# Row maxima of an attention kernel: bf16 parts in 32-column strips in place of block-diagonal f32r operands

### What is the reference?

```python
q = _apply_rope(q, cos, sin)
k = _apply_rope(k, cos, sin)
scores = jnp.einsum('bhqd,bhkd->bhqk', q, k) / jnp.sqrt(hd)
scores = jnp.where(causal, scores, -jnp.inf)
attn = jax.nn.softmax(scores, axis=-1)
y = jnp.einsum('bhqk,bhkd->bhqd', attn, v)
ascores = jnp.einsum('bhqd,xhkd->bhqk', q, ak) / jnp.sqrt(C)
ascores = gating[0] * jax.nn.softmax(ascores, axis=-1)
y = y + jnp.einsum('bhqk,xhkd->bhqd', ascores, av)
return jnp.einsum('btc,oc->bto', y.transpose(0, 2, 1, 3).reshape(B, T, C), w_proj)
```

### What does the change do?

The block-diagonal f32r product stays for the first two groups only. From the third group on the maxima are taken from the same bf16 parts as the scores, without the 16 partitions of the maximum: four products a piece, each with 32 query columns of one head as weights, into the four 32-partition strips of the bank. The f32r keys are kept for the first operand only, and six of the eight block-diagonal query operands are no longer built. The key operand has three buffers; the first is loaded before the queries, and the second and third before the groups begin. The memsets of ones and of the value operand move behind the low parts of the weights on GpSimd. The steps of a group come in another order, with scores in pairs, and 50 in place of 72 warm-up products stand before the first norm's transposes.

```diff
-WARM = {"x0": 72, "router0": 12, "router1": 10}
-QBD_BUFS = 3
+WARM = {"x0": 50, "router0": 12, "router1": 10}
+OPENING = 2
+KST_BUFS = 3
...
 GROUP_STEPS = [
-    ("s", 0), ("m", 0), ("s", 1), ("m", 1), ("s", 2), ("pv", 0), ("m", 2), ("s", 3), ("pv", 1), ("tr", 0), ("yt", 0), ("s", 4), ("m", 3),
-    ("pv", 2), ("s", 5), ("m", 4), ("pv", 3), ("s", 6), ("m", 5), ("pv", 4), ("s", 7), ("m", 6), ("pv", 5), ("s", 8), ("m", 7), ("pv", 6),
-    ("s", 9), ("m", 8), ("pv", 7),
+    ("s", 0), ("s", 1), ("m", 0), ("pv", 0), ("m", 1), ("s", 2), ("s", 3), ("pv", 1), ("m", 2), ("pv", 2), ("tr", 0), ("yt", 0), ("s", 4), ("s", 5),
+    ("m", 3), ("pv", 3), ("m", 4), ("s", 6), ("pv", 4), ("m", 5), ("pv", 5), ("s", 7), ("s", 8), ("m", 6), ("pv", 6), ("m", 7), ("pv", 7),
+    ("s", 9), ("m", 8),
 ]
...
-        khr = sb("khr", [P, NT, T], F32R)
+        khr = sb("khr", [P, T], F32R)
...
             store_parts(0)
             store_parts(1)
+            load_keys(0)
             store_parts(2)
             load_queries()
+            store_parts(3)
 
             sp.wait_ge(S("adapter_k_full"), 1)
-            load_keys(0)
-            store_parts(3)
+            load_keys(1)
             store_parts(4)
 
             sp.wait_ge(S("value_full"), KB)
             sp.wait_ge(S("adapter_v_full"), 1)
-            load_keys(1)
+            load_keys(2)
 
             sp.wait_ge(S(f"k{KEYS.index(4)}_parts_st"), 16)
+            sp.wait_ge(S("max_full"), OPENING * NMB)
             load_weight(0)
...
-                if g in (1, 3):
-
-                    sp.wait_ge(S("score_full"), NSC * (g + 1))
-                    load_keys(g // 2 + 2)
+                if g == 1:
+
+                    sp.wait_ge(S("score_full"), NSC * 2)
+                    load_keys(3)
...
-            gp.memset(vb[:, 1:KB, :, HD:HD + 1], 1.0).then_inc(S("v_set"), 1)
-            gp.memset(vb[:, 0:KB, :, HD + 1:VW], 0.0).then_inc(S("v_set"), 1)
...
             gp.tensor_copy(xql[:], xl[:, :, SHARE - 1::SHARE]).then_inc(S("xq_low"), 1)
+            gp.memset(vb[:, 1:KB, :, HD:HD + 1], 1.0).then_inc(S("v_set"), 1)
+            gp.memset(vb[:, 0:KB, :, HD + 1:VW], 0.0).then_inc(S("v_set"), 1)
+            gp.wait_ge(S("xq_low"), 1)
+            gp.wait_ge(S("v_set"), 2)
+            set_ones(0)
+            gp.wait_ge(S("ones0_set"), 1)
             add_turn(0)
...
-            spread_queries(2)
+            set_ones(1)
+            gp.wait_ge(S("ones1_set"), 1)
...
             for g in range(NG):
-                if g + QBD_BUFS < NG:
-                    spread_queries(g + QBD_BUFS)
...
-                if u != QUERIES:
-                    act.copy(khr[:, KEYS.index(u)], turn[u % 3][:]).then_inc(S("key_high"), 1)
...
             high_part(0)
+            act.wait_ge(S(f"unit{QUERIES}_full"), 1)
+            act.copy(khr[:], turn[0][:]).then_inc(S("key_high"), 1)
...
+                if n == OPENING * NMB:
+                    pe.wait_ge(S("qst_ld"), 16 * len(TERMS))
+                if w == 0 and g >= OPENING and g % 2 == 0:
+                    pe.wait_ge(S(f"kst{a}_ld"), 16 * len(TERMS))
...
                 for qb, k0, nk in MAX_BANKS[w]:
-                    last = pe.matmul(out[:, col:col + nk * P], qbd[g % QBD_BUFS][:, qb].rearrange("p h q -> p (h q)"),
-                                     khr[:, a, P * k0:P * (k0 + nk)], start=True, stop=True)
+                    if g < OPENING:
+                        last = pe.matmul(out[:, col:col + nk * P], qbd[g][:, qb].rearrange("p h q -> p (h q)"),
+                                         khr[:, P * k0:P * (k0 + nk)], start=True, stop=True)
+                    else:
+                        for hh in range(HG):
+                            h = HG * (g % 2) + hh
+                            last = pe.matmul(out[QB * hh:QB * (hh + 1), col:col + nk * P], qst[0:KR, h, a, QB * qb:QB * (qb + 1)],
+                                             kst[a % KST_BUFS][0:KR, h, P * k0:P * (k0 + nk)], start=True, stop=True)
                     col += nk * P
```

More of the change, by code:

```diff
@@ L154 @@
 K1 = 1024
-KEPT = plan(8 * K1, ("khr", 16 * K1), ("qst", 16 * K1), ("vb", 32 * K1), ("kst1", 16 * K1), ("qr", 4 * K1),
-            ("y_all", 4 * K1), ("qbd0", 4 * K1), ("qbd1", 4 * K1), ("qbd2", 4 * K1))
+KEPT = plan(8 * K1, ("kst0", 16 * K1), ("qst", 16 * K1), ("vb", 32 * K1), ("kst2", 16 * K1), ("qr", 4 * K1),
+            ("y_all", 4 * K1), ("qbd0", 4 * K1), ("qbd1", 4 * K1), ("swap1", 4 * K1))
 plan(KEPT, ("xh", 16 * K1), ("xl", 16 * K1), ("xqh", 4 * K1), ("xql", 4 * K1), ("wqh", 8 * K1), ("wql", 8 * K1),
@@ L159 @@
      ("parts0", 6 * K1), ("ath", 1280), ("atl", 1280), ("akbd", 1280))
-PLAN["turn1"], PLAN["swap1"] = PLAN["y_all"], PLAN["qbd2"]
+PLAN["turn1"] = PLAN["y_all"]
 plan(PLAN["xqh"], ("turn2", 4 * K1), ("swap2", 4 * K1))
-plan(PLAN["wqh"], ("parts1", 6 * K1), ("parts2", 6 * K1))
-plan(PLAN["kst1"], ("wvh", 8 * K1), ("wvl", 8 * K1))
+plan(PLAN["wqh"], ("parts1", 6 * K1), ("parts2", 6 * K1), ("khr", 4 * K1))
+plan(PLAN["kst2"], ("wvh", 8 * K1), ("wvl", 8 * K1))
 plan(KEPT, ("pt0", 18 * K1), ("pt1", 18 * K1), ("yts0", K1), ("yts1", K1), ("ynew0", 512), ("ynew1", 512))
 PLAN["wph"], PLAN["wpl"] = PLAN["wqh"], PLAN["wql"]
-PLAN["kst0"] = PLAN["wkh"]
+PLAN["kst1"] = PLAN["wkh"]
 plan(PLAN["cs"], ("asb0", 1280), ("asb1", 1280), ("pa0", 1280), ("pa1", 1280), ("avbd", 2 * K1), ("pat0", 2 * K1), ("pat1", 2 * K1))
@@ L169 @@
 plan(PLAN["cs"], ("wfh", 8 * K1), ("wfl", 8 * K1), ("ar", 1280), ("bias", 2 * K1), ("xin0", 2 * K1))
-plan(PLAN["khr"], ("wbh0", 8 * K1), ("wbl0", 8 * K1))
-plan(PLAN["kst0"], ("wbh1", 8 * K1), ("wbl1", 8 * K1))
+plan(PLAN["kst1"], ("wbh0", 8 * K1), ("wbl0", 8 * K1))
+plan(PLAN["kst2"], ("wbh1", 8 * K1), ("wbl1", 8 * K1))
 plan(PLAN["pt0"], ("xth0", 2 * K1), ("xth1", 2 * K1),
@@ L226, in build @@
         at_raw = tiny("at_raw", [P, CC, J])
-        khr = sb("khr", [P, NT, T], F32R)
+        khr = sb("khr", [P, T], F32R)
         qst = sb("qst", [P, TH, NT, NQ], BF16)
         vb = sb("vb", [P, KB, H, VW])
-        kst = [sb(f"kst{i}", [P, TH, T], BF16) for i in range(2)]
+        kst = [sb(f"kst{i}", [P, TH, T], BF16) for i in range(KST_BUFS)]
         qr = sb("qr", [P, NT, NQ])
         y_all = sb("y_all", [P, QT, C])
-        qbd = [sb(f"qbd{i}", [P, KB, HG, QB], F32R) for i in range(QBD_BUFS)]
+        qbd = [sb(f"qbd{i}", [P, KB, HG, QB], F32R) for i in range(OPENING)]
         xh, xl, x_raw = sb("xh", [P, CC, T], F32R), sb("xl", [P, CC, T], F32R), alias("x_raw", "xl", [P, CC, T])
@@ L344, in load_keys @@
                 for i, (_, n) in enumerate(TERMS):
-                    sp.dma_start(kst[a % 2][i:KR:len(TERMS)].rearrange("d (c h) t -> d c (h t)", h=HG), by_row(k_parts_d[a, n])).then_inc(S(f"kst{a}_ld"), 16)
+                    sp.dma_start(kst[a % KST_BUFS][i:KR:len(TERMS)].rearrange("d (c h) t -> d c (h t)", h=HG), by_row(k_parts_d[a, n])).then_inc(S(f"kst{a}_ld"), 16)
             def load_weight(n):
@@ L375, in _ @@
                     sp.dma_start(xin[0][:], d["xq"][0:P]).then_inc(S("xin0_ld"), 16)
-                if g in (1, 3):
-                    sp.wait_ge(S("score_full"), NSC * (g + 1))
-                    load_keys(g // 2 + 2)
+                if g == 1:
+                    sp.wait_ge(S("score_full"), NSC * 2)
+                    load_keys(3)
                 if g == NG - 3:
-                    sp.wait_ge(S("max_full"), NMB * NG)
+                    sp.wait_ge(S("score_full"), NSC * 4)
                     load_weight(2)
@@ L412, in spread_queries @@
             def spread_queries(g):
[L414 to L417, removed]
+                h = HG * g
+                gp.tensor_tensor(qbd[g][:], qr[:, 0].rearrange("p (j q) -> p j q", q=QB).unsqueeze(2).to_broadcast([P, KB, HG, QB]),
                                  hmask[:, h:h + HG].unsqueeze(1).unsqueeze(3).to_broadcast([P, KB, HG, QB]),
@@ L467, in _ @@
             gp.wait_ge(S("v_set"), 3)
-            set_ones(0)
-            gp.wait_ge(S("ones0_set"), 1)
             gp.wait_ge(S("part_low"), UNITS)
-            spread_queries(2)
+            set_ones(1)
+            gp.wait_ge(S("ones1_set"), 1)
             gp.wait_ge(S("value_full"), KB)
             gp.wait_ge(S("adapter_v_full"), 1)
-            gp.wait_ge(S("qbd_built"), 3)
-            set_ones(1)
-            gp.wait_ge(S("ones1_set"), 1)
+            set_ones(2)
+            gp.wait_ge(S("ones2_set"), 1)
             for g in range(NG):
-                if g + QBD_BUFS < NG:
-                    spread_queries(g + QBD_BUFS)
                 for kb in range(KB):
@@ L695, in turn_unit @@
                     ve.wait_ge(S("part_low"), u - 2)
-                    ve.wait_ge(S("key_high"), u - 2)
+                    ve.wait_ge(S("key_high"), 1)
                 if u == 0:
@@ L1071, in max_scores @@
                 a = g // 2
-                if w == 0:
+                if w == 0 and g < OPENING:
                     pe.wait_ge(S("qbd_built"), g + 1)
-                    pe.wait_ge(S("key_high"), a + 1)
```

(13 more changed lines are left out.)

### Where does the old version spend its time?

One profiled execution on the slowest core, in us unless ns is written; L12 is line 12 of the kernel. 1 busy time (PEld: TensorE's weight loads), 2 busy tenths in 40 slices (PEclk: granted clock), 3 DMA queues, 4 the chain that ended last, 5 costly groups with the idle time before them and its releaser, 6 DMA issues.

```text
span 203.2 us, 3925 instructions; the slowest of 8 cores (196.4 to 203.2 us)
## 1 busy us (share of the span) xinstructions
PE 183.2 (90%) x1514; PEld 132.8 (65%) x1514; DVE 149.7 (74%) x365; ACT 96.8 (48%) x174; POOL 99.9 (49%) x119
## 2 busy tenths in 40 slices
PE   7899999897699986699999999999998999989960
PEld 7788898685376863398555545555544679768840
DVE  0264699999999698973889898989604769763484
ACT  3387246423607411444658677676789710350200
POOL 8355045379977867401618686837441510045300
PEclk9999999999889999555899999999999999999997
DMA  5999930040449999980008921770391100000011
GB/s 117 290 249 366 258 93 3 0 155 0 156 155 226 229 243 276 217 260 0 3 0 202 250 75 50 194 203 5 34 376 17 46 0 5 0 0 3 0 53 52
DMA packets 11507, 24.68 MB, mean 121 GB/s; under 512 B 2768, under 2 KB 2976, under 8 KB 10400
## 3 DMA queue, kind: packets, MB, share of 16 engines
q1 hardware_dynamic: 11488, 24.43, 43.0%
HBM read 19.97 MB, written 4.46 MB: 120 GB/s over the span
## 4 chain that ended last, share of the span: by engine, by line
PE 65%; DVE 18%; issue 5%; ACT 5%; DMA 3%; POOL 2%; SPq 0%; POOLq 0%; DVEq 0%
PE ps L1082 12%; PE ps L1117 10%; PE ps L1132 10%; PE ps L279 8%; PE ps L281 8%; PE ps L280 8%; DMA x_raw<-in_xT 3%; DVE swap L706 3%; DVE swap L704 3%; DVE wvl L818 2%; ACT pt L630 2%; DVE swap L711 2%; DVE turn L703 2%; PE ps L972 2%; PE ps L1066 2%
## 5 line engine op out<-in xcount | busy, mean ns | idle before, releaser
L630 ACT ACTIVATE pt<-ps 128x480 f32<-128x480 f32 (+1 forms) x80 | 43.8, 559 | 26.0 <-PE ps L1117 25.9
L1082 PE MATMUL ps<-khr,qbd 128*128 128x512 f32 (+2 forms) x96 | 36.8, 436 | 5.3 <-DVE mx L763 2.3
L425 POOL TENSOR_SCALAR_AFFINE_SELECT pt<-pt 128x128 f32<-128x128 f32 x64 | 18.6, 318 | 38.6 <-ACT pt L630 38.6
L763 DVE CUSTOM_DVE_ANT_0 ps<-ps,cmask 128x128 f32<-128x128 f32 (+3 forms) x64 | 30.4, 509 | 3.8 <-PE ps L1082 3.4
L1117 PE MATMUL ps<-qst,kst 112*128 112x224 bf16 (+7 forms) x256 | 32.1, 241 | 0.0
L1132 PE MATMUL ps<-pt,vb 128*32 128x32 f32 (+7 forms) x512 | 28.0, 297 | 1.5 <-POOL pt L425 0.9
L765 DVE TENSOR_REDUCE mx<-ps 128x1 f32<-128x512 f32 x32 | 21.8, 687 | 7.1 <-PE ps L1082 7.0
L1082 PEld LDWEIGHTS ps<-khr,qbd 128*128 128x128 f32 x96 | 17.9, 208 | 11.3 <-DVE mx L763 5.5
L1117 PEld LDWEIGHTS ps<-qst,kst 112*128 112x128 bf16 x256 | 16.5, 104 | 11.9 <-issue 5.0
L1132 PEld LDWEIGHTS ps<-pt,vb 128*32 128x32 f32 x512 | 10.4, 108 | 13.5 <-issue 8.1
L417 POOL TENSOR_TENSOR qbd<-qr,hmask 128x1024 fp32r<-128x1024 f32 x8 | 16.1, 2018 | 0.2
(11 more groups left out here) (166 smaller groups left out, 384.9 us busy)
## 6 DMA issues: line engine op xcount, KB each, us to landing
kst<-k_parts_d SPq DMA_DIRECT2D x24, 256.0 KB, 6.7
k_parts_d<-parts SPq DMA_DIRECT2D x4, 768.0 KB, 8.7
x_raw<-in_xT SPq DMA_DIRECT2D x8, 256.0 KB, 7.8
wbl_raw<-in_B_T SPq DMA_DIRECT2D x2, 1024.0 KB, 8.7
qst<-q_parts_d SPq DMA_DIRECT2D x6, 256.0 KB, 5.3
wk_raw<-in_wkT SPq DMA_DIRECT2D x4, 256.0 KB, 7.3
wq_raw<-in_wqT SPq DMA_DIRECT2D x1, 1024.0 KB, 11.3
cs<-in_cs SPq DMA_DIRECT2D x1, 1024.0 KB, 13.7
```

The lines of the kernel that those rows point to most:

```text
L425: gp.affine_select(out=blk, in_=blk, compare_op=ALU.is_ge, fill=0.0, base=SHARE - 1, pattern=[[0, HG], [SHARE, QB]], channel_multiplier=-1 ...
L630: act.activation(dst, src, ACT.Exp, scale=float(HD) ** -0.5).then_inc(S("exp_done"), 1)
L763: last = ve.tensor_tensor_reduce(blk, blk, cmask[:, BANK - nk * P:], 1.0, NEG, ALU.add, ALU.max, m[:, 0, qb:qb + 1])
L1082: last = pe.matmul(out[:, col:col + nk * P], qbd[g % QBD_BUFS][:, qb].rearrange("p h q -> p (h q)"), khr[:, a, P * k0:P * (k0 + nk)], star ...
```

### How fast was the old version?

| | |
|---|---|
| median of 3 runs | 203.8 us (203.38 to 203.93) |
| profiled execution | 204.91 us, span of its slowest core 203.2 us |
| spans of the eight cores | 196.4 to 203.2 us |
| busy in the span: TensorE | 183.2 us (90%) |
| VectorE | 149.7 us (74%) |
| ScalarE | 96.8 us (48%) |
| GpSimd | 99.9 us (49%) |
| chain that ended last | TensorE 65%, VectorE 18% |

### What was expected?

TensorE was taken to bound the groups of four heads (busy 9.96 of 10 us), the vector engine close behind at 9.18. The sum was 203.8 - 3.0 - 0.5 + 0.8 = 201.1 us, between 197.0 and 204.2.

### Faster or slower?

Run time went up by 1.6%.

The changed kernel takes 206.9 us (206.53 to 207.41), the kernel before 203.7 us beside it: a ratio of 1.016, 95% interval 1.010 to 1.022. It is slower by 3.2 us.

What follows compares the result with a forecast made beforehand.

Steps and rivals of the forecast that it cites:

- the price of the new wait: Start of the first group, about 82 us: third group's first products need gathered queries and second key operand; charged 0.8 us.
- the strongest way to a slower kernel: Second key operand lands some 4 us late, TensorE idles, low-clock stretch grows: about 205.5 us; chance of slower 0.14.
- the first group gains 0.5 us: First group, at a granted clock near 0.57: bf16 products for the row maxima were given a gain of 0.5 us.
- its price for an f32r product, 0.40 us: Row maxima: one f32r product of 512 columns holds TensorE 0.40 us, against 0.31 us for 512 bf16 score columns.
- the later groups in total: Five groups at full clock: 0.6 us each, 3.0 us together, from TensorE time given back by bf16 maxima.
- the limit: Groups at full clock: vector engine still reads every maximum, idle only 0.82 of 10 us, so not all TensorE gain counts.

### Why was the prediction wrong?

It forecast 201.1 us, a gain of 2.7 us; the kernel took 206.9 us, 3.2 us more than before. The gain was sized right in total, and two costs in the opening were missed.

**The main cause.** TensorE waits 4.1 us at the start of the first group for the second key operand, which the maxima of the third group now need there. With the second key operand gathered ahead of the queries, and nothing else changed, the kernel took 202.5 us in place of 206.9: 4.4 us. With the wait taken away by reading the first key operand instead, and the first weight load later, it took 201.8 us: 5.1 us. Either is about 0.7% faster than the kernel before, where the change as a whole is 1.6% slower.

**The step that failed: the price of the new wait.** The prediction named this wait, as the strongest way to a slower kernel ("some 4 us late"), and yet charged 0.8 us for it in its sum. The prediction priced that way to a slower kernel at about 205.5 us; with 206.9 us it came out, though the prediction held it for the less likely one. The profile before gave reason to charge more: the DMA share on the slowest core was 1.01 from 70 to 80 us and 0.96 from 80 to 90 us, and the change put six more gathers ahead of the store of the query parts. The first of these stretches (busy us by engine, granted clock, DMA share, GB/s):

```profile
70.00:80.00 10.00, 7.94 (x36) 5.67 (x34) 8.09 (x25) 1.83 (x4) 7.19 (x3) 1.00 1.01 261
```

The store took 9.4 us to land instead of 3.7 us, the queries' gather started 5.7 us later, and the second key operand, behind both in program order, was issued up to 75 us and landed at about 85 us, while the first group was ready for it at 80.9 us. The issue order in the diff shows which transfers push back which; how far, 5.7 us here, only the trace after the change shows.

**The second step that failed: the first group gains 0.5 us.** It loses 2.7 to 3.8 us. At a granted clock of 0.50 (1.2 GHz) the same list of steps takes 11.75 us with strips and 10.87 us with f32r, and the clock comes back later on the cores that set the end. With f32r put back in that one group the kernel without the wait took 198.0 us in place of 201.8, and the kernel with the second key operand gathered first 199.8 us (two runs, on another chip) in place of 202.5. The other way round, strips in the first group of the kernel before took 206.8 us in place of 203.5. The prediction took its price for an f32r product, 0.40 us, from a place ahead of a weighted step. In the first group's list no such product stands beside a step in strips. Between scores it lasts 0.32 us until the next start and the four strips 0.34 us, at a granted clock of 1.00. The scores ahead of it last longer too, 0.30 us ahead of strips and 0.18 us ahead of f32r, so that the pair takes 0.64 us in place of 0.50. At 0.50, ahead of adapter products, it is 1.09 us in place of 0.93. Strips lose in this place at both clocks and gain ahead of a weighted step, so it is the neighbours and not the clock that turn the gain round. The low clock still matters, as the longer stretch runs in it and it ends later on some cores.

The Trainium skill, TensorEngine Tiling (Array Packing), section Tiling Modes, says that changing the tiling mode drains TensorE. The trace agrees in kind: at a granted clock of 1.00 four strips last until the next start 0.23 us ahead of a weighted step in strips and 0.34 us ahead of scores of all 128 columns, and the first group changes between the two forms at nearly every step. No run here separates the drain from other costs of the change of form.

**What was right: the later groups in total.** The prediction let five groups gain 0.6 us each, 3.0 us. Between the transposes of the maxima in the second and in the seventh group the time goes from 45.08 to 42.04 us: 3.04 us. That the total fits so well is in part luck, as the split differs: the middle groups gain 0.75 us (8.62 in place of 9.37 us), the first of the five 0.66 us, and the last, which runs half into a group without maxima, 0.14 us. The gain cannot be put down to the form alone, since the order of the steps changed with it. The four strips of a product together last 0.23 us ahead of a weighted step, less than the one f32r product, 0.41 us. The prediction also had the limit right: TensorE falls from 9.96 to 9.16 busy us in 10, and the vector engine, at 9.18 before, stands at 9.52, with 33% of the chain that ended last in place of 18%. The same page, section Performance Considerations, warns that emptying PSUM may become the bottleneck once tiling has sped up TensorE; the 9.52 us agree.

**The sum as the runs have it.** On the slowest core, profile against profile: + 4.1 us up to the first group's transpose of the maxima, + 2.3 us from there to the second group's, - 3.0 us over the five groups behind it, - 1.1 us from there to the end, together + 2.2 us, as the spans have it (205.4 against 203.2 us). By the trials: 203.7 - 3.0 - 1.1 + 2.7 to 3.8 (strips in the first group) + 4.4 to 5.1 (the wait) = 206.7 to 208.5 us, against 206.9 measured. The prediction had no term for the 1.1 us. Of these 0.7 us lie in the rest of the seventh group, which has no maxima in either kernel, so that only the order of its steps differs; another 0.3 us lie between the start of the warm-up products, 50 in place of 72, and the first feed-forward product (6.4 in place of 6.7 us).

**What stays open.** Why the clock comes back later with strips is not settled. In the three profiles with f32r in the first group (the kernel before and two of the trials) no core of 24 is at the low clock for more than 17.1 us after 74 us. In the three with strips and no wait 8 of 24 are there for 20.5 us. Whether less work in the array or the longer stretch does it was not told apart. The new order of steps within a group was not tried with f32r throughout, nor were the moved memsets and the shorter warm-up tried alone.

### What carries over to other kernels?

When a change makes a product need another operand, write down the landing time of that operand from the issue queue, in program order, before counting any gain; the 4.1 us of this wait, at a full DMA share, outweighed the 3.0 us from five groups. Price a new form of instruction beside the neighbours that it will have in the list: strips saved time ahead of other strips (0.23 in place of 0.41 us) and lost it between products of all 128 columns (0.64 in place of 0.50 us for the pair), both at full clock. Here the trials point to f32r for the maxima done in the first group, strips behind it, and the key operand gathered ahead of the queries.

### What did the runs show of the hardware?

- What four bf16 products of 32 columns cost beside one f32r product of 128 columns depends on what stands around them. Ahead of products in strips, at a granted clock of 1.00, they hold TensorE for 0.23 us against 0.41 us. Where no strips stand beside them, scores and strips together take 0.64 us against 0.50 us at 1.00, and 1.09 us against 0.93 us at 0.50.
- The low-clock stretch differs widely between the cores of one execution that run the same program: 10.2 us on core 5 and 23.9 us on six others after the change, with spans of 197.4 us and 203.0 us or more. The slowest core sets the time, so a change that lengthens the longest of these stretches costs time though the shortest stay as they were.
- The store of the query parts, 768 KB, took 3.7 us to land when it had the DMA engines to itself and 9.4 us behind 1.5 MB of gathers (six of 256 KB).
